# Perceiver-style decoder on one core: the second cross-attention's key chunks in other slots, GpSimd's parts held back, input loads in another order

**Trace summary.** How to read it: one execution, slowest core, us unless ns; L and a number is a source line. 1 busy time by engine, 2 the same in 40 slices (tenths; PEclk the granted TensorE clock), 3 DMA queues, 4 the chain that set the end, 5 groups by cost and what they waited for, 6 DMA issues and landing times.

```text
span 232.9 us, 5322 instructions
## 1 busy us (share of the span) xinstructions
PE 196.7 (84%) x2217; PEld 124.7 (54%) x2222; DVE 145.6 (63%) x370; ACT 99.4 (43%) x205; POOL 24.4 (10%) x32
## 2 busy tenths in 40 slices
PE   1986988575838979987999699999999998987994
PEld 0423752222228468744667376767677794253363
DVE  2363445789575354699688759888898332665740
ACT  2007005246344325523557447657666762110750
POOL 3000002645442310000000000000000000000000
PEclk9997999799795599997699979999999999999999
DMA  7999990004556374599999972999000000000000
GB/s 233 421 345 290 399 405 19 1 0 106 207 125 196 150 172 178 139 188 164 182 173 341 194 158 59 176 341 396 28 4 0 3 3 3 0 0 0 3 0 6
DMA packets 12478, 33.81 MB, mean 145 GB/s; under 512 B 1112, under 2 KB 7448, under 8 KB 11097
## 3 DMA queue, kind: packets, MB, share of 16 engines
q1 hardware_dynamic: 12022, 32.22, 49.8%
q10 hardware_dynamic: 434, 1.27, 1.4%
HBM read 28.64 MB, written 4.85 MB: 144 GB/s over the span
## 4 chain that ended last, share of the span: by engine, by line
PE 54%; DVE 29%; issue 10%; ACT 3%; DMA 2%; POOL 1%; POOLq 0%; DVEq 0%; ACTq 0%
DVE mx L1193 10%; PE PS L654 9%; PE PS L642 8%; PE PS L615 6%; PE PS L391 3%; PE PS L395 3%; DVE xn L351 3%; PE PS L368 3%; PE PS L452 3%; PE PS L419 2%; DVE scratch L960 2%; PE PS L781 2%; PE PS L441 2%; DMA bconst_sb<-bconst_dram 2%; PE PS L545 1%
## 5 line engine op out<-in xcount | busy, mean ns | idle before, releaser
L1193 DVE TENSOR_REDUCE mx<-PS 128x1 f32<-128x512 f32 (+1 forms) x104 | 63.0, 652 | 12.7 <-PE PS L615 11.6
L891 ACT ACTIVATE f<-PS 128x512 f32<-128x512 f32 (+1 forms) x104 | 53.6, 572 | 38.1 <-PE PS L642 37.6
L654 PE MATMUL PS<-f,v_ones 128*17 128x128 f32 x784 | 29.2, 284 | 2.0 <-issue 1.9
L654 PEld LDWEIGHTS PS<-f,v_ones 128*17 128x17 f32 x784 | 20.8, 100 | 7.8 <-issue 5.6
L368 PE MATMUL PS<-bconst_sb,zeros 128*128 128x512 bf16 x62 | 19.2, 432 | 5.1 <-DMA bconst_sb<-bconst_dram 4.8
L642 PE MATMUL PS<-q_stacked,ctxN 99*128 99x128 bf16 x196 | 21.4, 229 | 1.0 <-DVE q_stacked L1173 0.8
L642 PE MATMUL PS<-q_stacked,k_parts 99*128 99x128 bf16 x196 | 20.6, 223 | 0.8 <-DVE q_stacked L1173 0.5
L309 POOL TENSOR_TENSOR rstd<-vareps,first_sb 64x1 f32<-64x1 f32 x6 | 3.3, 547 | 167.5 <-DVE vareps L347 167.5
L615 PE MATMUL PS<-ctxN,q_stacked 96*128 96x512 bf16 (+1 forms) x52 | 19.7, 398 | 1.2 <-DVE mx L1193 0.7
L615 PE MATMUL PS<-k_parts,q_stacked 96*128 96x512 bf16 (+1 forms) x52 | 19.4, 382 | 0.0
L642 PEld LDWEIGHTS PS<-q_stacked,ctxN 99*128 99x128 bf16 x196 | 14.5, 102 | 8.1 <-issue 4.1
(11 more groups left out here) (261 smaller groups left out, 283.8 us busy)
## 6 DMA issues: line engine op xcount, KB each, us to landing
f<-f_dram SPq DMA_DIRECT2D x2, 2048.0 KB, 13.3
ctxT<-ctx_t_dram SPq DMA_DIRECT2D x5, 512.0 KB, 8.7
ctxN<-ctx_n_dram SPq DMA_DIRECT2D x5, 512.0 KB, 7.3
k_parts<-k_rows SPq DMA_DIRECT2D x4, 588.0 KB
ctxT<-up_dram SPq DMA_DIRECT2D x2, 1024.0 KB, 13.6
scratch<-down_dram SPq DMA_DIRECT2D x2, 1024.0 KB, 14.9
k_rows<-k_parts SPq DMA_DIRECT2D x3, 640.0 KB
k_parts<-k_rows SPq DMA_DIRECT2D x4, 392.0 KB
```

The lines of the kernel that those rows point to most:

```text
L654: mm = pe.matmul(PS[32 * i:32 * i + 17, 6 + hp % 2, 0:128], VX[:, 4 * g + i, hp, :], Pr[:, k % PROB_SLOTS, i * 128:i * 128 + 128], start=( ...
L891: ac.activation(Pr[:, k % PROB_SLOTS, 0:w], PS[:, MAX_BANKS + k % ST_BANKS, 0:w], ACT.Exp).then_inc(ready("probs"), 1)
L1193: ve.tensor_reduce(mx1[:, b, n:n + 1], PS[:, k % MAX_BANKS, 0:w], X, ALU.max).then_inc(ready("part_max"), 1)
```

**Starting point.**

| | us |
|---|---|
| median of 3 runs | 233.58 |
| lowest, highest run | 232.95, 236.66 |
| the profiled execution: its own time | 234.71 |
| the profiled execution: its span | 232.9 |

**Reference program.**

```python
x = x + L0_xattn(layernorm(x), ctx, ctx)   # one head: softmax(Q K^T / sqrt(128)) V over 6272 keys
x = x + L0_attn(layernorm(x))              # 16 heads of 8, RoPE, causal
x = x + L0_ffn(layernorm(x))               # 128 expert sets: argmax dispatch, f1, relu, f2
x = x + L1_xattn(layernorm(x), ctx)        # 16 heads of 8, relative bias, 6272 keys
x = x + L1_attn(layernorm(x))              # 8 heads of 128, RoPE, causal
x = x + L1_ffn(layernorm(x))               # 64 experts, top 8, plus a shared one
...
def L1_xattn(h, kv):
    q = (h @ Wq).reshape(B, S, H, D).transpose(0, 2, 1, 3)
    k, v = split_heads(kv @ Wkv)
    scores = einsum('bhsd,bhkd->bhsk', q, k) + rel_bias[buckets].transpose(2, 0, 1)[None]
    out = einsum('bhsk,bhkd->bshd', softmax(scores), v).reshape(B, S, E)
    return out @ Wo
```

**Modification.**

- Three key chunks (slots `s0` to `s2`) are computed between the first small matmuls of layer 0, in place of some `keep_clock` matmuls; their weights (`wkv1`) move to the front of the weight array and are loaded by themselves first. The rest of the weights, the constants and the row vectors are loaded after `ctxT` has landed.
- Key chunks may be computed in two halves (`h`, then `t`) in two slots: a1 and a2, b0 and b1, b4 and b5 now hold a half each. Bias pieces move from c0 to c3 to b6, c1 and c5; values move too.
- Rest buffers of key chunks lie in the room of the bias tiles, four instead of two. VectorE's waits for GpSimd are changed to match.
- GpSimd waits for `xn` of layers 1 and 2 before its memsets and low parts.
- Each stack from pair 2 on is read back in four column ranges (12 DMAs) rather than in one (3 DMAs).

```diff
@@ -53,7 +53,7 @@
 WEIGHT, WEIGHT_N = columns([
-    ("wvT0", D), ("wqkvT", 3 * D), ("woutT", D), ("ctrl", ES), ("biasT", 32), ("wq1", D), ("wkv1", 2 * D), ("wo1", D)])
+    ("wkv1", 2 * D), ("wvT0", D), ("wqkvT", 3 * D), ("woutT", D), ("ctrl", ES), ("biasT", 32), ("wq1", D), ("wo1", D)])
 LATE, LATE_N = columns([("routerT", E), ("sup", 256), ("sdn", 256), ("cbias", E)])
@@ -64,14 +64,19 @@
-SLOTS = {"a1": "k", "a2": "k", "a3": "kk", "b0": "k", "b1": "kk", "b2": "k", "b3": "kkv", "b4": "k",
-         "b5": "k", "b6": "kvv", "c0": "b", "c1": "bv", "c2": "b", "c3": "bv", "c4": "v", "c5": "v", "c6": "vv", "c7": "vvv",
-         "d0": "vv", "d1": "vvv", "m0": "vv", "m1": "vv", "m2": "v", "m3": "v", "m4": "v", "m5": "v"}
-UNITS, SLOT_UNITS = [], {}
+SLOTS = {"s0": "k", "s1": "k", "s2": "k", "a1": "h", "a2": "t", "a3": "kk", "b0": "h", "b1": "tk", "b2": "k", "b3": "kk", "b4": "h",
+         "b5": "t", "b6": "kbv", "c0": "v", "c1": "b", "c2": "v", "c3": "v", "c4": "v", "c5": "bbv", "c6": "v", "c7": "vvvv",
+         "d0": "v", "d1": "vvv", "m0": "vv", "m1": "vv", "m2": "vv", "m3": "vv", "m4": "v", "m5": "v"}
+UNITS, SLOT_UNITS, SLOT_STEPS = [], {}, {}
 for _slot, _kinds in SLOTS.items():
-    SLOT_UNITS[_slot] = list(range(len(UNITS), len(UNITS) + len(_kinds)))
+    _at = len(UNITS)
+    SLOT_STEPS[_slot] = []
     for _kind in _kinds:
-        UNITS.append((_kind, sum(k == _kind for k, _ in UNITS)))
+        SLOT_STEPS[_slot].append((len(UNITS), _kind))
+        if _kind != "h":
+            _kind = "k" if _kind == "t" else _kind
+            UNITS.append((_kind, sum(k == _kind for k, _ in UNITS)))
+    SLOT_UNITS[_slot] = list(range(_at, len(UNITS)))
 assert [sum(k == kind for k, _ in UNITS) for kind in "bkv"] == [4, len(CHUNKS), (NT + 1) // 2]
@@ -79,6 +84,7 @@
 STACKS = 5
+STACK_CUTS = [0, 1536, 3072, 4608, S]
 PAIR_ROWS = 3 * 2 * HD
@@ -169,6 +175,7 @@
         r1 = scratch[:, 4736:5760].rearrange("p (r c) -> p r c", r=2)
+        rk = BT[:, 1:3, :, :].rearrange("p a t n -> p (a t n)").bitcast(F32).rearrange("p (r c) -> p r c", r=4)
         UP = CT[:, 0:4096]
@@ -260,6 +267,11 @@
+            def stack_all(hp):
+                for c0, c1 in zip(STACK_CUTS, STACK_CUTS[1:]):
+                    stack_keys(hp, c0, c1, ready(f"k_stack{hp % STACKS}"))
             sp.wait_ge(ready("x"), 1)
@@ -270,14 +282,14 @@
                 sp.dma_start(k6[hp][96:96 + ONES, :], ones).then_inc(ready(f"k_stack{hp}"), 16)
-                stack_keys(hp, 0, S, ready(f"k_stack{hp}"))
+                stack_all(hp)
             sp.wait_ge(ready("x"), 3)
...
                 sp.wait_ge(ready("scores_t"), 13 * (hp - STACKS + 1))
-                stack_keys(hp, 0, S, ready(f"k_stack{hp % STACKS}"))
+                stack_all(hp)
             for half in range(2):
@@ -296,7 +308,8 @@
-            return r1[:, i % 2, 0:SPLIT_COLS[i][2]]
+            kind, _, w = SPLIT_COLS[i]
+            return rk[:, i % 4, 0:w] if kind else r1[:, i % 2, 0:w]
@@ -323,13 +336,15 @@
             next(powers)
+            low_parts(0, len(SLOT_UNITS["s0"] + SLOT_UNITS["s1"] + SLOT_UNITS["s2"]))
             next(powers)
+            gp.wait_ge(ready("xn"), 2)
             gp.memset(c_in, 0.0).then_inc(ready("c_zeros"), 1)
             gp.memset(c_pg, 0.0).then_inc(ready("c_zeros"), 1)
-
             early = sum(u in SPLIT_OF for u in range(SLOT_UNITS["b5"][0])) - 1
-            low_parts(0, early)
+            low_parts(len(SLOT_UNITS["s0"] + SLOT_UNITS["s1"] + SLOT_UNITS["s2"]), early)
             next(powers)
+            gp.wait_ge(ready("xn"), 3)
             low_parts(early, len(SPLIT_COLS))
@@ -369,10 +384,10 @@
             def fill(slot):
-                for u in SLOT_UNITS[slot]:
+                for u, step in SLOT_STEPS[slot]:
                     kind, n = UNITS[u]
                     bank = 4 + u % 3
-                    if u >= 3:
+                    if u >= 3 and step != "t":
                         k, m = UNITS[u - 3]
@@ -388,8 +403,12 @@
                         c, w = CHUNKS[n]
-                        pe.matmul(PS[:, bank, 0:w], we("wkv1")[:, 0:D], CT[:, c:c + w], start=True, stop=True)\
-                            .then_inc(ready("part_ps"), 1)
+                        lo, hi = {"k": (0, w), "h": (0, w // 2), "t": (w // 2, w)}[step]
+                        if slot[0] == "s":
+                            wait_ctx(pe, c, w)
+                        mm = pe.matmul(PS[:, bank, lo:hi], we("wkv1")[:, 0:D], CT[:, c + lo:c + hi], start=True, stop=True)
+                        if step != "h":
+                            mm.then_inc(ready("part_ps"), 1)
                     else:
@@ -399,23 +418,26 @@
             pe.wait_ge(ready("bconst_in"), 16)
-            keep_clock(6, 0)
+            keep_clock(3, 0)
             transpose_xn(pe, 0)
-            keep_clock(2, 0)
+            pe.wait_ge(ready("wkv1_in"), 16)
+            fill("s0")
             pe.wait_ge(ready("xnT"), 1)
             pe.matmul(PS[:, 3, 0:T], fi("wqT0"), xnT[:, 0, :], start=True, stop=True).then_inc(ready("q0_ps"), 1)
-            keep_clock(2, 0)
+            fill("s1")
             pe.wait_ge(ready("q0"), 1)
...
             mm.then_inc(ready("qb0_ps"), 1)
-            keep_clock(1, 0)
+            fill("s2")
             pe.wait_ge(ready("qk0"), 2)
...
                 wait_ctx(pe, b * 512, w)
+                if b >= 4:
+                    pe.wait_ge(ready("part_rest"), b - 3)
                 mm = pe.matmul(PS[0:64, b, 0:w], qk0[:, :], CT[:, b * 512:b * 512 + w], start=True, stop=True)
@@ -460,7 +482,7 @@
                     turn_probs(k)
-                if k < 2:
+                if k < 1:
                     keep_clock(3, 6)
@@ -604,9 +626,9 @@
                 elif hp < STACKS and n == 0:
-                    pe.wait_ge(ready(f"k_stack{hp}"), 64)
+                    pe.wait_ge(ready(f"k_stack{hp}"), 16 + 192)
                 elif n == 0:
-                    pe.wait_ge(ready(f"k_stack{hp % STACKS}"), 48 if hp - STACKS < 2 else 112)
+                    pe.wait_ge(ready(f"k_stack{hp % STACKS}"), 192 if hp - STACKS < 2 else 16 + 384)
                 if 1 <= k < 4:
@@ -807,11 +829,8 @@
         def _(ac):
+            ac.dma_start(WE[:, 0:2 * D], weight[:, 0:2 * D]).then_inc(ready("wkv1_in"), 16)
             ac.dma_start(BC[:, :], bconst).then_inc(ready("bconst_in"), 16)
-            ac.dma_start(CO[:, :], const).then_inc(ready("const_in"), 16)
-            ac.dma_start(WE[:, :], weight).then_inc(ready("weight_in"), 16)
-            ac.dma_start(RO[:, :], row).then_inc(ready("row_in"), 16)
-
             mids = [0]
@@ -819,6 +838,8 @@
                     ac.wait_ge(ready("part_rest"), i + 1)
+                    if i == len(CHUNKS):
+                        ac.wait_ge(ready("part_low"), i)
                     ac.activation(part_dst(i, 1), as_part(rest(i), i), ACT.Copy).then_inc(ready("part_mid"), 1)
@@ -840,6 +861,13 @@
+            for n in range(3):
+                fill(f"s{n}")
+            middle_parts(3)
+            ac.wait_ge(ready(f"ctxT_in{len(PIECES) - 1}"), 16)
+            ac.dma_start(WE[:, 2 * D:], weight[:, 2 * D:]).then_inc(ready("weight_in"), 16)
+            ac.dma_start(CO[:, :], const).then_inc(ready("const_in"), 16)
+            ac.dma_start(RO[:, :], row).then_inc(ready("row_in"), 16)
             ac.wait_ge(ready("exp_bias0"), 1)
@@ -955,7 +983,9 @@
                         ve.wait_ge(ready("part_high"), i + 1)
-                        if i >= 2:
+                        if UNITS[u][0] == "k" and i >= 4:
+                            ve.wait_ge(ready("part_low"), i - 3)
+                        if UNITS[u] in (("b", 2), ("b", 3)):
                             ve.wait_ge(ready("part_low"), i - 1)
@@ -1105,7 +1137,6 @@
                              in1=bcast(col[:, 34:36], GROUP, inner=True), op=ALU.is_equal).then_inc(ready("permT"), 1)
-            fill("c0")
             ve.wait_ge(ready("perm_ps"), 1)
@@ -1139,16 +1170,13 @@
                                         in1=bcast(co("emask"), 4), op0=ALU.max, op1=ALU.mult).then_inc(ready("inner"), 1)
+            fill("c5")
             ve.wait_ge(ready("inter_ps"), 1)
             ve.tensor_copy(c_y, PS[:, 3, 0:256]).then_inc(ready("inter"), 1)
-            fill("c4")
             residual(3, 2)
-            fill("c5")
-            fill("c6")
             normalise(ve, 3)
-            fill("c7")
             ve.wait_ge(ready("q1_ps"), 1)
@@ -1162,8 +1190,6 @@
                                  in1=co("qmask").rearrange("p (a t) -> p a t", a=2), op=ALU.mult).then_inc(ready("q1_masked"), 1)
-            fill("d0")
-            fill("d1")
             ve.wait_ge(ready("q6_ps"), 1)
```

**After the run.** The edit saved 5.9% of the run time.

The changed kernel takes 219.65 us (median of 4 runs, 219.44 to 220.04), the kernel before 235.03 us in the same comparison (median of 4 runs, 232.95 to 236.66). The ratio is 0.941, with a 95% interval of 0.936 to 0.947; it leaves out the two runs of the kernel before that took over 236.4 us, which are over 1.5% above its fastest and count as slow. The profiled execution took 219.75 us with a span of 217.6 us, against 234.71 and 232.9.

A forecast was written before the change was run, and what follows sets the result against it. A serial chain through small layers bounds the span up to 95 us, then TensorE and VectorE bound layer 3. Gains of 5.0 + 3.9 + 0.6 + 1.7 + 1.8 = 13.0, less 1.5, give 233.6 - 11.5 = about 222 us, range 216 to 228.

The forecast's parts named there:

- Layer 3: From 95 us, bound by TensorE and VectorE: the change hardly touches it, it only starts earlier; no gain counted.
- VectorE held up by GpSimd: Normalisations of layers 1 and 2: GpSimd's work delays them, and holding it back frees about 3.1 + 1.9 = 5.0 us.
- Half chunks: Key chunks on the chain through the small layers shrink to halves, giving 1.0, 1.2 and 1.7 us, together 3.9.
- one subtraction less: Ahead of layer 1's norm: one subtraction fewer gives 0.6 us.
- slots of the experts' layer: Experts' layer: values leave four slots, against two bias pieces added to another; net gain 1.7 us.
- The first layer: Layer 0: idle matmuls go, giving 1.0 us, and the context lands without weights and constants beside it, giving 0.8.
- The step that failed: First layer: the early key chunks fit where idle matmuls stood; no cost was counted for them.
- the smaller reads: Layer 3, part of the slower-kernel case: smaller stack reads make pair 2 wait some 3 us; slower by over 2% had 0.04.

**Why the prediction was right in its time and wrong in two of its steps.**

The prediction was 222 us with 216 to 228; the kernel took 219.65 us against 235.03. That it came so near is partly luck, as two misses offset each other in part; without the 5.9 us that layer 3 gave unforeseen, it would have taken about 225.6. The gain has two main causes. The small layers between the first layer's output and layer 3 won 10.5 us, where the prediction looked for the gain. Layer 3 itself won 5.9 us, which the prediction did not count. The largest single cause that a run isolates lies there: the key stacks are read back in four column ranges. With only that undone in the changed kernel, it took 227.6 us instead of 219.65; with only that done in the kernel before, it took 230.2 instead of 235.0. Next comes that GpSimd's work waits for the normalised rows: without it the changed kernel took 222.6 us, 3.0 more. The other 7 us or so of the 10.5 belong to the half chunks, the moved slots and the subtraction, and no run isolates them.

- **VectorE held up by GpSimd: right in cause, too large in the sum.** The prediction put 5.0 us on the two normalisations that took 3.4 and 2.3 us instead of 0.34. They take 0.34 now. Without GpSimd's waits the changed kernel has them at 2.3 us each, the first ending 0.08 us after GpSimd's work, and takes 3.0 us more. With the waits alone in the kernel before, 3.4 us were won in the stretch that holds the two rows. The Trainium skill says in "SBUF — State Buffer", section "Who interferes with whom", that VectorE and GpSimd share a port pair, that for VectorE's instructions which use two ports or read two SBUF inputs one of the two engines takes it for a whole instruction, and that the other then fully blocks. The trace agrees that VectorE's row lasts until GpSimd is done, with 3.42 us instead of 0.34 before; but it was held through two memsets and two subtractions of GpSimd back to back (39.89 to 43.31 us), not through one instruction. One hold is still there: at 44.18 us of the kernel after, while GpSimd worked from 42.81 to 45.16, an addition of two SBUF tiles on VectorE (L1090) takes 1.27 us where its counterpart at 49.21 us before took 0.42. It takes 1.27 us without GpSimd's waits too, so they did not bring it.
- **Half chunks, one subtraction less, slots of the experts' layer: near.** From the first layer's output to the first scores of layer 3, the chain lost 10.5 us (61.5 us before, 51.0 after), where 5.0 + 3.9 + 0.6 + 1.7 = 11.2 was the sum. As the hold gave some 3.3 of it and not 5.0, the rest gave about 7.2, and not 6.2; no run splits it up. The half chunks take 0.63 us in a1 and b0 and 0.85 in b4. Some was given back: at 45.83 us a half and a whole chunk in slot b1 took 2.00 us on TensorE, in a place where VectorE carried the chain before. Halves are possible only as three of the 13 chunks moved to the first layer, so part of this gain has to be set against what those cost there.
- **The first layer: wrong.** It was to give 1.8 us, since idle matmuls go and the context lands without weights and constants beside it, and the early chunks were to fit where idle matmuls stood. It cost 1.2 us. The 1.8 us did come, behind the start of the scores: from the first score matmul to the layer's output the chain took 23.3 us before and 21.5 after. The loads account for 1.1 of it: up to the last pieces of the row maximum it took 6.4 us before and 5.3 after, and the weight loads of the score matmuls waited 1.5 us for pieces of `ctxT` before and not at all after. But the scores started 3.0 us later. The three early chunks took 4.5 us on the chain (2.00, 1.49 and 1.05) in places where idle matmuls had taken 1.7 (0.97, 0.43 and 0.32). The step that failed took a full chunk for no longer than the idle matmuls that it replaced. The load of the idle matmuls' operand, which landed 1.7 us later behind the new weights, was the suspect; with these two loads swapped TensorE started 1.7 us earlier, and the scores still started at 13.2 us instead of 13.5. The price is within what the granted clock does to this layer, 1.5 to 1.8 us from one profile to another, but it shows at either clock: output at 34.9 instead of 33.7 us where the clock fell near 20 us, and, where it stayed at 1.00, at 33.2 in the changed kernel with these loads swapped and at 32.2 in the kernel before with GpSimd's waits.
- **Layer 3: wrong.** The prediction said that the change hardly touches it and only makes it start earlier, and named the smaller reads only as a risk of some 3 us. It shrank by 5.9 us between its first and eighth pair. Before, TensorE stood still for 1.7 us in a run of matmuls with nothing recorded that it waited for, and intervals between two pairs were up to 13.8 us. In all three profiled kernels that read a stack in one range and do not wait between stacks there is such a stop, of 1.7 to 3.4 us, and the pairs take 75.3 to 77.5 us; in the four with four ranges there is none, and the pairs take 71.2 to 71.9. With one range per stack in the changed kernel, but each stack waited for before the next one was issued, there is none either; the pairs take 73.7 us and the kernel 221.8. What goes with the stops is the amount that stands in the queue, and not the length of the rows: a 512 KB load issued behind the stacks landed 19 to 21 us after its issue in the three kernels with a stop, after 4.4 us in the one that waits for each stack and after 3.6 in the changed one.
- **What the stop is.** It stays open. In all four such stops of the three kernels a packet of the instruction queue ended 1.4 to 1.7 us before TensorE went on, and in the longest one this packet came 10.6 us after the one ahead of it, and the next after 5.3. An instruction fetch that is late behind the stacks fits this; no run isolated it, and packets as long stand in the changed kernel without a stop. The Trainium skill says in "Runtime: NRT & Kernel Launch", section "Instruction fetch mechanics", that a sequencer fetches its instructions through its own DMA queue in blocks of 16 KiB and that this is mostly hidden. The size agrees (17 packets, 0.28 MB); if the stops are such fetches, they were not hidden here, by 1.1 to 3.4 us.
- **The granted clock.** The stop accounts for 1.7 of the 5.9 us. Slower matmuls account for 3.6: over the eight pairs TensorE was busy 72.8 us before and 69.2 after, at a mean granted clock of 0.93 and 0.98. Before, it was 0.87 over 13 us from 134.2, just after the stop; the changed kernel with one range had the same over 13 us from 134, just after its own. But it was also 0.75 over 13 us from 108.2, with no stop in front, and that fall is left open. It lies where the first two intervals between the row maxima were 2.5 us longer than after the change. Neither of the other two kernels with such a stop has a first interval as long (9.2 us and not 11.2), so that part of the 5.9 us is not shown to come from the reads.

**What to carry to other kernels.**

A long queue of DMA that nothing waits for was not free here (4.8 to 7.9 us): look for idle time of an engine without a recorded cause while the queues are full, and keep less in flight by smaller pieces or a wait. When GpSimd works in the shadow of a serial chain, read the duration of VectorE's short instructions one by one: the same line at 0.34 and at 3.4 us shows a hold that no list of waits names. Work put where idle matmuls stood is priced by its own rows, at the speed that TensorE has in that place.

**What the runs showed of the hardware that was not expected.**

The first early chunk took 2.00 us at 8.21, and two chunks of the same shape took 1.92 us together at 38.39, at a granted clock of 1.00 in both stretches. The idle matmuls at 6.47 us took 0.48 us each; two of them at 85.41 us took 0.27 each. So a granted clock of 1.00 in the first microseconds did not mean TensorE at the speed that it has later. With the first two loads of ScalarE's queue swapped TensorE started 1.7 us earlier, and yet a chunk still took 1.85 us at 11.4 us. An instruction packet of 16 KB took about 1.35 us while the queues were full, and 0.9 to 1.1 us in the changed kernel after 136 us. A 512 KB load landed 21.3 us after its issue behind the nine reads of three stacks, and 3.6 us after it behind the same bytes in 36 reads, which took SyncE 18 us to issue.
